# Expert hidden rows laid out alike in every block, routing weights spread by VectorE and TensorE, and one attention pair moved in the opening

### Which function is being tuned?

```python
h = tok(x)                                     # silu and sigmoid features, projected; h is 2 x 4096 x 64
n = layernorm(h)                               # gated attention:
u, v, base = split(silu(norm(n) @ W_uv + b_uv))
q, k = base * gamma0 + beta0, base * gamma1 + beta1
h = h + (u * (square(relu(q @ k.T / sqrt(128))) @ v)) @ W_o + b_o
z = layernorm(h)                               # causal attention and experts:
z1 = z + causal_attention(rmsnorm(z))
flat = rmsnorm(z1)
probs = softmax(flat @ router.T)               # 8 experts
tp = top2(probs); weights = tp / (sum(tp) + 1e-9) at the chosen experts, 0 elsewhere
for e in range(8):                             # hidden width 170 for each expert
    out += weights[:, e] * ((silu(flat @ w1[e].T) * (flat @ w3[e].T)) @ w2[e].T)
h = h + z1 + out
```

### What does the change do?

Each block of 128 hidden rows now holds 16 rows of each of the 8 experts (padded with zero rows, 11 blocks of 128 again), so one tile of routing weights serves all blocks. VectorE's last ranking operation writes each weight 16 times over (128 x 512 in place of 128 x 32), TensorE turns it with four transposes, and ScalarE copies the result to SBUF; the store to DRAM and the broadcast transfers are gone, for both halves. GpSimd's sum of double blocks of w2 is gone too. In the opening, the weighing of pair 0 and the scores of pair 4 stand ahead of the last moments and scales, and the turned rows of chunk 3 ahead of both; the values of chunk 2 move from pair 1 to pair 2.

```diff
-HIDDEN = NE * EHID
-HM = -(-HIDDEN // P)
+ROWS = P // NE
+HM = -(-EHID // ROWS)
+HIDDEN = HM * P
+DOWN = HM * C
...
-    dve.tensor_tensor(b["turned"][:].rearrange("p e t -> p t e"), prob[:], bcast(top[:], 2, NE), ALU.mult).then_inc(ranked, 1)
+    dve.tensor_tensor(b["turned"][:].rearrange("p t (e r) -> p t e r", r=ROWS), bcast(prob[:], 3, ROWS), bcast(bcast(top[:], 2, NE), 3, ROWS), ALU.mult).then_inc(ranked, 1)
+
+def spread_over_rows(pe, out, turned, ident):
+
+    for t in range(CT):
+        last = pe.transpose(out[:, t * P:(t + 1) * P], turned[:, t, :], ident[:])
+    return last
...
-        ("turn_h", 3), ("key_high", 2), ("moments", 3), ("key_rest", 2), ("value", 1), ("value_high", 1), ("rows", 3), ("scales", 2),
-        ("split", 4)]
+        ("turn_h", 3), ("key_high", 2), ("value", 1), ("value_high", 1), ("key_rest", 2), ("rows", 3), ("weigh", 0),
+        ("scores", 4), ("moments", 3), ("scales", 2), ("split", 4)]
...
-    jobs[2].append(("rows", 4))
+    jobs[2] += [("value", 2), ("value_high", 2), ("rows", 4)]
...
-    for c in range(2, CHUNKS):
+    jobs[3].append(("rest", 2))
+    for c in range(3, CHUNKS):
         jobs[2 * c - 3] += [("value", c), ("value_high", c)]
         jobs[2 * c - 2].append(("rest", c))
...
-        pairs = [[("weigh", t)], [("scores", t + AHEAD)] if t + AHEAD < ALL_PAIRS else []]
+        pairs = [[("weigh", t)] if t else [], [("scores", t + AHEAD)] if 0 < t < ALL_PAIRS - AHEAD else []]
...
-    blocks[final][EXPERT_PIECES].append(("expert_down",))
...
-                        waiting += [(RANK_UNITS, ("weights", 0)), (RANK_UNITS, ("spread", 0))]
+                        waiting.append((RANK_UNITS, ("weights", 0)))
...
-                pe.transpose(bank(("weights", n))[0:NE * CT, 0:P], b["turned"][:].rearrange("p e t -> p (e t)"),
-                             ident[:]).then_inc(turn_ready, 1)
+                spread_over_rows(pe, bank(("weights", n)), b["turned"], ident).then_inc(turn_ready, 1)
...
-                act.activation(keep.wT[:], bank(("weights", n))[0:NE * CT, 0:P], ACT.Copy).then_inc(taken_by_act, 1)
+                act.wait_ge(pairs_summed, ALL_PAIRS)
+                act.activation(routing[:, n, :], bank(("weights", n)), ACT.Copy).then_inc(taken_by_act, 1)
...
-            wait_taken(sp, TURN["weights", LAST])
-            sp.dma_start(keep.routed[LAST].rearrange("e (t p) -> (e t) p", p=P), keep.wT[:]).then_inc(routed_stored, 16)
-            sp.wait_ge(routed_stored, 16)
-            for k in range(HM):
-                for e, first, end in routing_rows(k):
-                    sp.dma_start(spread_rows[LAST][k][first:end, :],
-                                 keep.routed[LAST][e, :].partition_broadcast(end - first)).then_inc(spread_in[k], 16)
...
-                pe.transpose(pT[0:NE * CT, 0:P], b["turned"][:].rearrange("p e t -> p (e t)"), ident[:]).then_inc(turn_ready, 1)
+                spread_over_rows(pe, pT[:], b["turned"], ident).then_inc(turn_ready, 1)
...
-                        act.activation(keep.wT[:], pT[0:NE * CT, 0:P], ACT.Copy).then_inc(taken_by_act, 1)
+                        act.activation(routing[:, n, :], pT[:], ACT.Copy).then_inc(taken_by_act, 1)
...
-                    dve.wait_ge(spread_in[k], 16 * len(routing_rows(k)))
+                    wait_taken(dve, TURN["weights", LAST])
...
-                dve.tensor_tensor(part[0:rows, g % SLOTS, :], pB[0:rows, g % B_BANKS, :], spread_rows[n][k][0:rows, :],
+                dve.tensor_tensor(part[:, g % SLOTS, :], pB[:, g % B_BANKS, :], routing[:, n, :],
                                   ALU.mult).then_inc(part_made, 1)
```

More of the change, by code:

```diff
@@ L590, in __init__ @@
         self.sums = m.sb("sums", [P, HALVES, CT])
-        self.routed = [nc.dram_tensor(f"routed{n}", (NE, CH), F32, kind="Internal").ap() for n in range(HALVES)]
         self.b = {"prob": m.sb("prob", [P, CT, NE]), "no_less": m.sb("no_less", [P, CT, COMPARED]),
                   "ahead": m.sb("ahead", [P, CT, NE]), "behind": m.sb("behind", [P, CT, NE]),
-                  "top": m.sb("top", [P, CT]), "turned": m.sb("turned", [P, NE, CT])}
+                  "top": m.sb("top", [P, CT])}
         self.both = m.sb("both", [P, CT, 2, NE])
-        self.wT = m.sb("wT", [NE * CT, P])
         self.mean_square = m.sb("mean_square", [P, CT])
@@ L633, in attentions @@
     down = o.sb("down", [P, CHUNKS * CH])[:, 0:DOWN]
-    w1hi, w1lo, w3hi = (o.sb(name, [P, HIDDEN], F32R) for name in ("w1hi", "w1lo", "w3hi"))
-    o.sb("gap_hi", [P, SEQ - 3 * HIDDEN])
-    w3lo = o.sb("w3lo", [P, HIDDEN], F32R)
+    w1hi, w1lo, w3hi, w3lo = (o.sb(name, [P, HIDDEN], F32R) for name in ("w1hi", "w1lo", "w3hi", "w3lo"))
     w1raw, w3raw = (o.sb(name, [P, HIDDEN]) for name in ("w1raw", "w3raw"))
-    o.sb("gap_lo", [P, SEQ - 3 * HIDDEN])
-    places = o.sb("spread", [P, 2 * TILES * GH // CH + 2 * SLOTS, CH])
-    spread_rows = [[places[:, n * HM + k, :] for k in range(HM)] for n in range(HALVES)]
+    routing = o.sb("routing", [P, HALVES, CH])
+    keep.b["turned"] = o.sb("turned", [P, CT, P])
+    o.sb("gap", [P, 2 * SEQ + 2 * TILES * GH + 2 * SLOTS * CH - 6 * HIDDEN - HALVES * CH - CT * P])
     attn_lo = o.sb("attn_lo", [P, SLOTS, 2 * CH], F32R)
@@ L769, in attentions @@
         ranked = m.sem("ranked")
-        routed_stored = m.sem("routed_stored")
-        spread_in = m.sem("spread_in")
         experts_in = m.sem("experts_in")
@@ L1140, in load_experts @@
                 sp.dma_start(down, d["w2"]).then_inc(down_in, 16)
[L1142 to L1146, removed]
-                for k in range(HM):
-                    for e, first, end in routing_rows(k):
-                        sp.dma_start(spread_rows[n][k][first:end, :],
-                                     keep.routed[n][e, :].partition_broadcast(end - first)).then_inc(spread_in, 16)
             for kind, *args in PLAN:
@@ L1154, in _ @@
                     load_experts()
-                elif kind == "spread":
-                    spread_weights(*args)
-            sp.wait_ge(spread_in, 16 * sum(len(routing_rows(k)) for k in range(HM)))
             sp.wait_ge(down_in, 16)
@@ L1447, in expert_split @@
                 pool.wait_ge(experts_in, 64)
-                pool.wait_ge(scores_ready, ALL_PAIRS)
+                pool.wait_ge(pairs_summed, ALL_PAIRS)
                 chain.then(pool.tensor_scalar(raw[:, own], raw[:, own], weights["ln2"][:, 0:1], None, ALU.mult))
@@ L1451, in expert_split @@
                 split_weights(pool, chain, raw[:, own], hi[:, own], lo[:, own])
[L1453 to L1461, removed]
             for kind, *args in PLAN:
@@ L1486, in _ @@
                     expert_split(*args)
-                elif kind == "expert_down":
-                    expert_down()
                 elif kind == "late_parts":
@@ L1694, in _ @@
                     rank(*args)
-    return (w1hi, w1lo, w3hi, w3lo, down), spread_rows
+    return (w1hi, w1lo, w3hi, w3lo, down), routing
 def by_dve_taken(step):
@@ L1704, with experts @@
 ROWS_AT, ROUTE_AT, RANK_AT, WEIGHTS_AT = 2, 3, (4, 5, 6), 7
-def experts(nc, d, H, ident, parts, keep, expert_weights, spread_rows, out):
+def experts(nc, d, H, ident, parts, keep, expert_weights, routing, out):
     OVERLAP = 4
@@ L1717, in experts @@
     ORDER = [first for last in sorted(GROUPS) for first in GROUPS[last]]
-    blocks = hidden_blocks()
-    starts = np.cumsum([0] + [(e1 - e0) * C for _, e0, e1 in blocks])
     w1hi, w1lo, w3hi, w3lo, w2 = expert_weights
@@ L1768, in experts @@
         ranked = m.sem("ranked")
-        routed_stored = m.sem("routed_stored")
-        spread_in = [m.sem(f"spread_in{k}") for k in range(HM)]
         x3_added = m.sem("x3_added")
@@ L1842, in turn_weights @@
                 pe.wait_ge(ranked, 1)
-                pe.transpose(pT[0:NE * CT, 0:P], b["turned"][:].rearrange("p e t -> p (e t)"), ident[:]).then_inc(turn_ready, 1)
+                spread_over_rows(pe, pT[:], b["turned"], ident).then_inc(turn_ready, 1)
             def project(g):
                 n, k = divmod(g, HM)
-                rows = blocks[k][0]
-                cols = slice(k * P, k * P + rows)
+                cols = slice(k * P, (k + 1) * P)
                 if k == 0 and n == LAST:
@@ L1853, in project @@
                 for w in (w1hi, w1lo):
-                    last = pe.matmul(pA[0:rows, g % A_BANKS, :], w[:, cols], fT[n][:], start=w is w1hi, stop=w is w1lo)
+                    last = pe.matmul(pA[:, g % A_BANKS, :], w[:, cols], fT[n][:], start=w is w1hi, stop=w is w1lo)
                 last.then_inc(a_ready, 1)
@@ L1858, in project @@
                 for w in (w3hi, w3lo):
-                    last = pe.matmul(pB[0:rows, g % B_BANKS, :], w[:, cols], fT[n][:], start=w is w3hi, stop=w is w3lo)
+                    last = pe.matmul(pB[:, g % B_BANKS, :], w[:, cols], fT[n][:], start=w is w3hi, stop=w is w3lo)
                 last.then_inc(b_ready, 1)
@@ L1865, in sum_pair @@
                 for j in range(2):
```

(32 more changed lines are left out.)

### Where does the old version spend its time?

The page is one execution under the profiler, slowest core; times in us unless marked ns, Lnnn a source line. Parts: engine busy times, 40 slices in busy tenths (PEclk is TensorE's granted clock), DMA queues, the critical chain, the costliest instruction groups (busy, mean ns, idle before and its releaser), DMA issues. The chain is left out here.

```text
span 625.4 us, 10243 instructions; the slowest of 8 cores (620.6 to 625.4 us)
## 1 busy us (share of the span) xinstructions
PE 597.4 (96%) x3568; PEld 423.1 (68%) x3568; DVE 460.7 (74%) x744; ACT 429.1 (69%) x551; POOL 317.5 (51%) x542
## 2 busy tenths in 40 slices
PE   8878999999999999999999999999998999999897
PEld 3346777888877777877777787777775444666653
DVE  2876879867777677877778978887996766650845
ACT  5774677677777777677676676676656777688632
POOL 1455657864553760981682286077165105370545
PEclk9998999999999999999999999999999999999999
DMA  8200002000000000000000000000014000027054
GB/s 165 41 0 2 1 1 22 2 1 0 2 1 1 1 1 1 0 2 1 1 1 0 1 1 1 2 1 1 1 30 99 3 1 2 2 40 145 0 104 94
DMA packets 9234, 12.03 MB, mean 19 GB/s; under 512 B 4458, under 2 KB 5290, under 8 KB 9162
## 3 DMA queue, kind: packets, MB, share of 16 engines
q1 hardware_dynamic: 7968, 11.04, 8.8%
q0 software_dynamic: 784, 0.34, 0.5%
q10 hardware_dynamic: 432, 0.00, 0.0%
HBM read 11.42 MB, written 0.29 MB: 19 GB/s over the span
## 5 line engine op out<-in xcount | busy, mean ns | idle before, releaser
L1240 ACT ACTIVATE ga.attn<-at.banks 128x1024 f32<-128x1024 f32 x128 | 131.7, 1029 | 116.9 <-PE at.banks L917 101.9
L1558 DVE TENSOR_TENSOR over.attn_lo<-ga.attn,ga.attn_hi 128x1024 fp32r<-128x1024 f32 x128 | 165.5, 1293 | 4.2
L1586 DVE TENSOR_REDUCE at.peaks<-at.banks 128x1 f32<-128x512 f32 x144 | 95.7, 686 | 60.3 <-PE at.banks L980 43.8
L1242 ACT ACTIVATE ga.attn<-ga.attn 128x1024 f32<-128x1024 f32 x128 | 136.1, 1063 | 4.1
L915 PE MATMUL at.banks<-ga.qhi,ga.khi 128*128 128x512 f32 x256 | 109.1, 426 | 0.9 <-DVE ga.klo L1544 0.8
L929 PE MATMUL at.banks<-ga.attn_hi,ga.Vhi 128*128 128x512 f32 x256 | 108.5, 424 | 1.1 <-DVE ga.attn_hi L1554 1.1
L917 PE MATMUL at.banks<-ga.qhi,ga.klo 128*128 128x512 f32 x256 | 101.7, 397 | 0.0
L916 PE MATMUL at.banks<-ga.qlo,ga.khi 128*128 128x512 f32 x256 | 101.3, 396 | 0.0
L930 PE MATMUL at.banks<-ga.attn_hi,ga.Vlo 128*128 128x512 f32 x256 | 101.2, 395 | 0.0
L1554 DVE CAST ga.attn_hi<-ga.attn 128x1024 fp32r<-128x1024 f32 x128 | 96.6, 755 | 6.2 <-ACT ga.attn L1242 5.9
L933 PE MATMUL at.banks<-over.attn_lo,ga.Vhi 128*128 128x512 f32 x256 | 79.9, 393 | 0.1
(11 more groups left out here) (273 smaller groups left out, 889.2 us busy)
## 6 DMA issues: line engine op xcount, KB each, us to landing
tok.x<-x SPq DMA_DIRECT2D x8, 256.0 KB, 7.6
over.spread<-routed SPq DMA_DIRECT2D x12, 160.0 KB, 5.7
over.spread<-routed SPq DMA_DIRECT2D x6, 256.0 KB, 6.1
over.spread<-routed SPq DMA_DIRECT2D x4, 224.0 KB
over.w1raw<-w SPq DMA_DIRECT2D x2, 340.0 KB, 4.8
over.w3raw<-w SPq DMA_DIRECT2D x2, 340.0 KB, 6.7
over.spread<-routed SPq DMA_DIRECT2D x10, 64.0 KB
over.down<-w SPq DMA_DIRECT2D x1, 576.0 KB, 7.8
```

The costliest lines, as they stand in the source:

```text
L1240: act.activation(attn[:, i % SLOTS, :], both, ACT.Relu).then_inc(relu_made, 1)
L1242: act.activation(attn[:, i % SLOTS, :], attn[:, i % SLOTS, :], ACT.Square).then_inc(squared, 1)
L1558: dve.tensor_tensor(attn_lo[:, i % SLOTS, :], attn[:, i % SLOTS, :], attn_hi[:, i % SLOTS, :].bitcast(F32), ALU.subtract).then_inc(lo_made, 1)
L1586: dve.tensor_reduce(peaks[:, h, c:c + 1], bank(step), AX.X, ALU.max).then_inc(taken_by_dve, 1)
```

### What were the times without the change?

| | |
|---|---|
| median of 3 runs | 626.19 us |
| profiled execution, its own time | 627.18 us |
| its span on the slowest core (core 7) | 625.4 us |
| TensorE busy | 597.4 us, 96% |
| VectorE, ScalarE, GpSimd busy | 460.7, 429.1, 317.5 us |
| granted TensorE clock, 50 to 60 us | 0.91 |
| granted TensorE clock, 60 to 70 us | 0.83 |
| TensorE busy, 600 to 610 us | 8.47 of 10 us |
| TensorE busy, 610 to 626 us | 10.72 of 16 us |

### What happened to the run time?

Run time stayed within half a per cent, up by 0.35%.

The changed kernel takes 628.88 us (median of 18 runs) against 626.63 us: ratio 1.0035, 95% interval 1.0025 to 1.0044. It is slower, where 623.0 us was forecast. The profiled execution took 628.52 us, its longest span is 626.7 us. In 16 of the 18 executions the slowest core took 626.1 to 627.1 us; of the other two one had 625.8 us, and in the other the cores of one die ran at a mean clock of 0.91 to 0.95 and took up to 651.4 us.

The account below looks back on a forecast made before the run. The prediction took the span as bound by TensorE almost throughout (96% busy), so only its gaps could be won: 626.2 - 1.2 (experts' block) - 2.0 (opening), about 623.0 us, range 620.6 to 625.6.

Parts of the forecast that it names:

- 1.2 us gained in the experts' block: Experts' block: removing the transfers gains 2.5 us, less 1.3 us of added costs, net about 1.2 us.
- 2 us in the opening: Opening: filling TensorE's gaps gains 2 us, part of it clock, though much of the first gap's gain returns.
- TensorE's first wait: Opening, ahead of chunk 3's turned rows: 3.25 us, mostly filled by weighing pair 0 and scores of pair 4.
- a second wait, 2.50 us: Opening, for chunk 4's turned rows: hangs on VectorE, GpSimd and ScalarE, whose later scales make it longer.
- Moving the weighing of pair 0 and scores of pair 4 forward: Opening: this work fills most of TensorE's 3.25 us first wait; part of the 2 us counted there.
- The warning in the prediction: Opening: late scales hold back chunk 4, both gaps reappear as one at lower clock, costing 3 us; 628.0 us in all.
- A slower kernel: Whole kernel: slower by over 0.3%, chance 0.06, against 0.74 faster by over 0.3% and 0.20 within 0.3%.
- The added costs: TensorE's path: 0.5 us wider ranking write, 0.4 us four transposes, 0.4 us first half's transposes during causal attention; 1.3 us.
- The gain of 2.5 us from the transfers' removal: Experts' block: TensorE's 1.53 us stop goes, plus about 1.0 us from short waits on later blocks' transfers.
- an estimate of 1.0 us for later waits: Experts' block: short waits on later blocks' transfers, which keep GpSimd late at the end, go; about 1.0 us gained.

### Why was the prediction wrong?

It forecast 623.0 us, from 1.2 us gained in the experts' block and 2 us in the opening; the measured ratio was 1.0035 (1.0025 to 1.0044), about 2.2 us slower.

**The main cause: TensorE's lower clock in the opening.** The prediction knew that TensorE's first wait there, 3.25 us, would be filled by moved work, and that a second wait, 2.50 us, hung on other engines and would grow. It took the balance as 2 us gained, "part of it clock". That is the step that failed, in sign. The matmuls filled the first wait, and the waits that remain, 0.91, 0.29, 0.43 and 1.85 us on one core between 52 and 59 us, lie close together. Among them the granted clock fell to half, and stayed there for 13.7 to 17.1 us on four of eight cores in the profiled execution; before, no stretch in the opening was longer than 6.8 us. On two of the four the clock fell during the wait of 1.85 us. On the other two it fell earlier, behind the wait of 0.91 us and ahead of the rest; here is one of them (core 3), where the matmuls are longer from 53.12 us on:

```profile
52.58 0.47 PE L906 MATMUL at.banks<-ga.attn_hi,ga.Vhi 128*128 128x512 f32 x1 [0.91 <-DVE ga.attn_hi L1506]
52.88 0.40 PE L907 MATMUL at.banks<-ga.attn_hi,ga.Vlo 128*128 128x512 f32 x1
53.12 0.57 PE L906 MATMUL at.banks<-ga.attn_hi,ga.Vhi 128*128 128x512 f32 x1
53.48 0.63 PE L907 MATMUL at.banks<-ga.attn_hi,ga.Vlo 128*128 128x512 f32 x1
```

Those four needed 539.4 to 539.6 us from the end of the token stage (the last write of H) to the experts' block, the other four 536.5 to 537.4, and the cores of the kernel before 535.8 to 537.4. The metric takes the slowest core, so four cores that lose time are as bad as eight. Low clock ahead of the projection of chunk 4 cost nothing: slow and quick cores reach it 17.5 us after the last write of H, since on a quick core TensorE waits 1.50 us there and on a slow one 0.24 us. What cost was the rest of the low stretch, the 9.4 to 9.7 us behind the start of that projection, in which TensorE had work without a break. A later projection that the other four cores start 137.8 to 138.5 us after the last write of H starts at 140.7 to 140.9 us on the four with the long low stretch, and the distance stays so to the experts' block.

The proof is by adding work: with 18 thrown-away matmuls in those waits, one wait added for their sake and one moved, and nothing taken away, the low stretch was gone on every core, the stage took 536.5 to 536.8 us everywhere, and the ratio to the kernel before went from 1.0035 to 0.9978 (0.9961 to 0.9995). With the old opening put back under the changed experts' part the ratio was 0.9999 (0.9976 to 1.0021). With the new opening alone it was 1.0017 (0.9999 to 1.0035), with seven cores at half clock for 10.2 or 13.7 us.

The Trainium skill, page TensorE: Matmul & The Clock Gate, section A second HAM failure mode: psum-queue depth-cycling, says of another kernel that its TensorE idles briefly and often between groups of matmuls, and swings between its two clock levels for that. The trace agrees in part: no single wait was longer than 1.85 us when the clock fell, but here it fell once, for 13.7 to 17.1 us, and did not swing.

**The order itself gains nothing.** Moving the weighing of pair 0 and scores of pair 4 forward was counted as time won. But the projection of chunk 4 started 17.5 us after the last write of H, where it had been 17.25 us: TensorE waits there for VectorE's turned rows of chunk 4, as before, the end of a chain over VectorE and GpSimd, and the time that it no longer waits ahead of chunk 3's projection it waits elsewhere. On a core that stayed at full clock its waits of the opening add up to 5.2 us (0.25, 0.91, 0.29, 0.42, 1.85, 1.50), where they were 3.25 and 2.50 us. Even with all waits filled in both orders, and so at full clock, the new one reached the experts' block 536.5 to 536.8 us after the last write of H and the old one 536.2 to 536.4. The warning in the prediction, that the late scales may bring both gaps back as one with more matmuls at the lower clock and cost 3 us in the opening, for 628.0 us in all, was near the truth: the lower clock it had right. The gaps came back as several short ones, though, and chunk 4 was only 0.2 us later. A slower kernel was given a chance of 0.06.

**The experts' block: the costs right, the gain read from one core.** The added costs were put at 0.5 us for VectorE's 16-fold write, 0.4 us for four transposes in place of one, and 0.4 us more for the first half's transposes, ahead of the block. Narrowing the write took 0.47 us off the block, leaving out three transposes another 0.32 us. For the third, with the old opening and the changed experts' part the way to the block was 0.3 to 0.5 us longer on average than before, on cores with the same low stretches; that this is the transposes alone is not shown. The gain of 2.5 us from the transfers' removal was mis-sized. It was worked out from TensorE's stop of 1.53 us behind VectorE's wait of 5.37 us, rows of the slowest core, and an estimate of 1.0 us for later waits. On another core of the same execution VectorE waited at most 2.58 us at once, and TensorE did not stop at all; these are core 5's rows before, the waits of VectorE and then TensorE's busy time:

```profile
601.31 0.69 DVE L1984 TENSOR_TENSOR ex.part<-ex.pB,over.spread 128x512 f32<-128x512 f32 x1 [2.58 <-DMA over.spread<-routed]
...
605.96 0.69 DVE L1984 TENSOR_TENSOR ex.part<-ex.pB,over.spread 128x512 f32<-128x512 f32 x1 [1.54 <-DMA over.spread<-routed]
```
```profile
600.00:610.00 10.00, 10.00 (x46) 1.00 0.72 191
```

Before, six cores took 38.7 to 38.8 us from the block's start to the last result, one 39.6 and one 41.4; after, all eight take 39.9. So in this block the change costs 1.2 us on six cores and gains 1.4 us on the one that happened to be slowest; on the six the removal of the transfers was worth nothing that shows. Of the 1.2 us, 0.8 are the write and the transposes; 0.35 appear only together with the new opening. In the timeline VectorE there scales a late block 3.54 us behind the start of TensorE's preceding sums (3.18 us with the old opening), and GpSimd and the last sums follow it as much later. The first row has the new opening, the second the old one:

```profile
616.93 1.29 DVE L1920 TENSOR_TENSOR ex.part<-ex.pB,over.routing 128x512 f32<-128x512 f32 x2 [1.91 <-issue]
```
```profile
614.83 0.69 DVE L1919 TENSOR_TENSOR ex.part<-ex.pB,over.routing 128x512 f32<-128x512 f32 x1 [1.55 <-PE ex.pB L1798]
```

The records of VectorE's semaphore waits, which the timeline leaves out, show where the 0.35 us come from. With all the computation in place, VectorE's wait ends there 32.6 us after the start of the block with either opening. With the old opening VectorE's next instruction starts 0.04 us later, with the new one 0.40 us later; with the old opening the same pause of 0.40 us stands one instruction earlier, ahead of the wait, where it costs nothing. VectorE makes one semaphore wait fewer in the new opening (971 records of its instructions against 972 in all), so a pause at a fixed place of its program falls one instruction further on. This is so on all eight cores of all six profiled kernels with the changed experts' part. On each of them one 8 KB packet of the queue that loads instructions starts 0.6 to 0.9 us behind the pause. That the pause comes from this loading is likely, not shown.

**The sum on the slowest core** of each profiled execution: 0.87 us from a later last write of H (a spread between cores that exists in all kernels), 2.01 us lost between it and the experts' block, 1.42 us gained in the experts' block, 0.10 us behind it. That is 1.36 us, the difference of the two spans, 626.72 and 625.36 us.

**Not tried:** the experts' part with a cheaper spreading of the weights, the waits filled one by one to see which of them brings the clock down, and an instruction more or less in VectorE's program.

### What carries over to other kernels?

A wait that is filled by moving work forward is not won if what comes behind it still waits for another engine: compare the start of the first instruction behind the last wait, counted from a mark ahead of the move. Where TensorE has several waits in a few microseconds, count the clock as part of their price and look at the granted clock of every core, since one slow core sets the time; thrown-away matmuls in the waits are a cheap test and here they gave also the fastest kernel measured (625.18 us, ratio 0.9971, with the old opening and the changed experts' part). Whether the kernel before would gain as much by them was not measured. Before taking a transfer's wait as a gain, read it on several cores: here the slowest core was the one where it happened to be longest.

### What did the runs show of the hardware that was not expected?

A TensorE that is busy can stay at half clock: on four cores of the changed kernel it was busy for 9.75 or 9.76 of the 10 us from 60 to 70 us at a granted clock of 0.50 (here core 6).

```profile
60.00:70.00 10.00, 9.76 (x28) 0.50 0.01 2
```

Cores that run the same instructions at nearly the same times fall on either side. In one execution, one core of the changed kernel had no low stretch between 40 and 75 us, two had 3.4 us, a third also 3.4 us but earlier, and four 13.7 or 17.1 us.

In the kernel before, the store of the second half's routing weights to DRAM took 2.4 us for 16 KB from issue to landing on core 7, and 1.4 us on the others. The broadcasts that follow it differ from core to core in one execution, with a median from issue to landing for the 160 KB ones of 3.1 us on core 1 and 5.7 us on core 7.

VectorE paused for 0.40 us between two instructions late in the experts' block, at the same place of its program on every core; with one instruction fewer in the opening, some 550 us earlier, the pause stood behind a wait in place of ahead of it, and the block was 0.35 us longer.
